# A 16-wide cross attention recast in 32-row and 32-column strips of TensorE

### What does this kernel compute?

```python
def _L2_xattn_ref(q, k, v, Wq, bq, Wk, bk, Wv, bv, Wo, bo):
    import jax, jax.numpy as jnp
    import numpy as np
    import math
    B, S, D, H = (2, 512, 256, 16)
    DK = D // H
    bs = q.shape[0]
    qh = (q @ Wq.T + bq).reshape(bs, -1, H, DK).transpose(0, 2, 1, 3)
    kh = (k @ Wk.T + bk).reshape(bs, -1, H, DK).transpose(0, 2, 1, 3)
    vh = (v @ Wv.T + bv).reshape(bs, -1, H, DK).transpose(0, 2, 1, 3)
    scores = jnp.einsum('bhqd,bhkd->bhqk', qh, kh) / math.sqrt(DK)
    attn = jax.nn.softmax(scores, axis=-1)
    out = jnp.einsum('bhqk,bhkd->bhqd', attn, vh)
    concat = out.transpose(0, 2, 1, 3).reshape(bs, -1, D)
    return concat @ Wo.T + bo

x = x + _L2_xattn_ref(_layernorm(x), ctx, ctx, Wq, bq, Wk, bk, Wv, bv, Wo, bo)   # q: 16x100x256, k and v: 16x361x256
```

### What does the change do?

`cross_attention` is replaced by `narrow_attention`, which computes the same block.

- Queries are projected for four sequences at a time (400 columns) and kept in two copies, for the even and the odd heads, each with the other parity multiplied by zero. A score product contracts over the 32 rows of a pair of heads; the two heads of a unit lie in different 32-row strips, and their products alternate.
- The values are kept in two 32-column versions of each pair of heads, with zeros in place of the other head. For four units at a time (a chunk of 128 features) the output products have 32 columns of values as weights and 100 columns of transposed probabilities moving, and write four strips of 32 partitions. Even and odd heads accumulate in the same strip.
- The sums of the exponentials come from as many products again, with ones in place of the values. `accum_out` is gone. DVE takes the reciprocal of 128x100 sums and multiplies, once for each chunk, and the result is already transposed.
- The maxima are negated by the reduction; the scale is folded into the queries.
- The loop goes two units per step; ScalarE copies the third chunk of the transposed probabilities; GpSimd has only its part of the next layer norm.

```diff
@@ -1312,510 +1312,6 @@
-def cross_attention(k, tag, hd, biased, masked):
-    nc = k.nc
-    pe, act, dve, pool, sp = nc.tensor, nc.scalar, nc.vector, nc.gpsimd, nc.sync
-    ...
@@ -2184,6 +1680,363 @@
+def narrow_attention(k, tag):
+    ...
+    pe, act, dve, sp = nc.tensor, nc.scalar, nc.vector, nc.sync
+    HD, STRIP, SCALE, UNITS, CUNITS = 16, 32, 0.25, 8, 4
+        ...
+        heads8, heads8_loaded = s.plain("head_features")
+        whole = s.ring("whole_weight", 2, [P, DC, D])
+        ctx = s.sb("contextT", [P, DC, S2])
+        parts = s.ring("context_hi_lo", 2, [P, 2, DC, S2 + 1], F32R)
+        parity, q_plain = s.sb("head_parity", [P, 2]), s.ring("queries", 2, [P, GC])
+        q = s.ring("queries_by_parity", QRING, [P, 2, 2, GC], F32R)
+        kT = s.ring("kT", KRING, [P, 2, S2 + 1], F32R)
+        v = s.ring("values_by_parity", 2, [P, KC, D // STRIP, 2 * STRIP])
+        probs, pT = s.ring("probs", 4, [P, 2, S2]), s.ring("probsT", TRING, [P, KC, 2, T])
+        top, ones = s.ring("neg_max", 4, [P, 2]), s.sb("ones_by_parity", [P, 2, STRIP])
+        ...
+        def heads_of(n):
+
+            u = n % UNITS
+            return u // CUNITS, u % CUNITS // 2, (u % 2 * 2, u % 2 * 2 + 1)
+
+
+        def ahead(n, queries, keys, values, context):
+
+            b, r = n // UNITS, n % UNITS
+            if (n + 5) % CUNITS == 0 and (n + 5) % (GB * UNITS) < UNITS and n + 5 < N:
+                queries((n + 5) // UNITS // GB, (n + 5) % UNITS // CUNITS)
+            if 0 <= n + 3 < N and (n + 3) % CUNITS == 0:
+                keys((n + 3) // UNITS, (n + 3) % UNITS // CUNITS)
+            if 0 <= r - 2 < KC and b + 1 < B:
+                values(b + 1, r - 2)
+            if r == 5 and b + 2 < B:
+                context(b + 2)
+
+        def tensor():
+            ...
+            def queries(g, m):
+                bank = one.claim(pe, ("q", g, m))
+                if g == NG - 1 and m == 0:
+                    for c in range(DC):
+                        pe.wait_ge(*k.cur.xnT_done(c))
+                gemm(pe, bank.t[:, 0:GC], [(wq[:, c, m * P:(m + 1) * P], k.xnT[:, c, g * GC:(g + 1) * GC])
+                                           for c in range(DC)]).then_inc(bank.full, 1)
+            ...
+            def scores(n):
+                b, (c, e, strips) = n // UNITS, heads_of(n)
+                turn, cols = b // GB * DC + c, slice(b % GB * T, (b % GB + 1) * T)
+                slot = two.claim(pe, ("scores", n))
+                if n % CUNITS == 0:
+                    if b % GB == 0:
+                        pe.wait_ge(*q_lo.at(2 * (turn + 1)))
+                    pe.wait_ge(*one.emptied(("k", b, c)))
+                for step, (x, y) in enumerate(((0, 0), (0, 1), (1, 0))):
+                    for i, j in enumerate(strips):
+                        rows = slice(j * STRIP, (j + 1) * STRIP)
+                        ins = pe.matmul(slot.t[0:T, i, 0:S2 + 1], q[turn % QRING][rows, x, e, cols],
+                                        kT[(b * DC + c) % KRING][rows, y, :], start=(step == 0), stop=(step == 2))
+                ins.then_inc(slot.full, 1)
+
+            def transposes(n):
+                for half, kcs in enumerate((range(KC - 1), range(KC - 1, KC))):
+                    bank = one.claim(pe, ("pT", n, half))
+                    if half == 0:
+                        pe.wait_ge(*two.emptied(("scores", n)))
+                    for j, kc in enumerate(kcs):
+                        k0, kn = KEY_CHUNKS[kc]
+                        for i in range(2):
+                            ins = pe.transpose(bank.t[0:kn, (2 * j + i) * T:(2 * j + i + 1) * T],
+                                               probs[n % 4][0:T, i, k0:k0 + kn], k.ident[0:T, 0:T])
+                    ins.then_inc(bank.full, 1)
+
+            def heads(chunk):
+                b, c, last = chunk // DC, chunk % DC, chunk * CUNITS + CUNITS - 1
+                bank = one.claim(pe, ("heads", chunk))
+                for half in range(2):
+                    pe.wait_ge(*one.emptied(("pT", last, half)))
+                if c == 0:
+                    pe.wait_ge(*v_zeroed.at(2))
+                    pe.wait_ge(*ones_set.at(3))
+                    for kc in range(KC):
+                        pe.wait_ge(*one.emptied(("v", b, kc)))
+                for col, weight in ((0, lambda kn, kc, j, e: v[b % 2][0:kn, kc, 4 * c + j, e * STRIP:(e + 1) * STRIP]),
+                                    (P, lambda kn, kc, j, e: ones[0:kn, e, :])):
+                    for e in range(2):
+                        for kc, (k0, kn) in enumerate(KEY_CHUNKS):
+                            for j in range(P // STRIP):
+                                n = chunk * CUNITS + e * 2 + j // 2
+                                ins = pe.matmul(bank.t[j * STRIP:(j + 1) * STRIP, col:col + T], weight(kn, kc, j, e),
+                                                pT[n % TRING][0:kn, kc, j % 2, :], start=(e == 0 and kc == 0),
+                                                stop=(e == 1 and kc == KC - 1))
+                ins.then_inc(bank.full, 1)
+            ...
+            for n in range(-UNITS, N + 6, 2):
+                for i in range(2):
+                    if 0 <= n < N:
+                        scores(n + i)
+                if chunk_done(n - 3) >= 0:
+                    heads(chunk_done(n - 3))
+                if last_of(n - 5) >= 0:
+                    k.nxt.tensor(last_of(n - 5), one)
+                for i in range(2):
+                    ahead(n + i, queries, keys, values, lambda b: None)
+                if last_of(n - 3) >= 0:
+                    out(last_of(n - 3))
+                for i in range(2):
+                    if 0 <= n - 2 < N:
+                        transposes(n - 2 + i)
+
+        def scalar():
+            ...
+            def exponents(n):
+                S = two.tile(("scores", n))
+                act.wait_ge(*max_done.at(n + 1))
+                if n >= 4:
+                    act.wait_ge(*one.full(("pT", n - 4, 1)))
+                for i in range(2):
+                    ins = act.activation(probs[n % 4][0:T, i, :], S[0:T, i, 0:S2], ACT.Exp, bias=top[n % 4][0:T, i:i + 1],
+                                         scale=1.0)
+                ins.then_inc(two.free(("scores", n)), 1)
+
+            def transposed(n):
+                key, kn = ("pT", n, 1), KEY_CHUNKS[KC - 1][1]
+                act.wait_ge(*one.full(key))
+                if n >= TRING:
+                    act.wait_ge(*one.full(("heads", (n - TRING) // CUNITS)))
+                act.activation(pT[n % TRING][0:kn, KC - 1], one.tile(key)[0:kn, 0:2 * T]
+                               .rearrange("p (i t) -> p i t", t=T), ACT.Copy).then_inc(one.free(key), 1)
+            ...
+        def vector():
+            ...
+            def queries(g, m):
+                turn, key = g * DC + m, ("q", g, m)
+                qp, tile = q_plain[turn % 2], q[turn % QRING]
+                dve.wait_ge(*one.full(key))
+                if turn == 0:
+                    dve.wait_ge(*bq_loaded.at(1))
+                if turn >= 2:
+                    dve.wait_ge(*q_lo.at(2 * (turn - 1)))
+                dve.tensor_scalar(qp[:], one.tile(key)[:, 0:GC], bq[:, m:m + 1], None, ALU.add
+                                  ).then_inc(one.free(key), 1)
+                for e in range(2):
+                    dve.wait_ge(*q_hi.at(2 * turn + e + 1))
+                    dve.scalar_tensor_tensor(out=tile[:, 1, e, :], in0=qp[:], scalar=parity[:, e:e + 1],
+                                             in1=tile[:, 0, e, :].bitcast(F32), op0=ALU.mult, op1=ALU.subtract
+                                             ).then_inc(q_lo.tick(), 1)
+
+            ...
+            def values(b, kc):
+                kn, key = KEY_CHUNKS[kc][1], ("v", b, kc)
+                by_head = lambda t: t.rearrange("p (a e d) -> p a e d", e=2, d=HD)
+                dve.wait_ge(*one.full(key))
+                if kc == 0 and b >= 2:
+                    dve.wait_ge(*one.full(("heads", DC * (b - 2) + DC - 1)))
+                if kc == 0 and b == 0:
+                    dve.wait_ge(*bv_loaded.at(1))
+                    dve.wait_ge(*v_zeroed.at(2))
+                dve.tensor_tensor(v[b % 2][0:kn, kc].rearrange("p a (s d) -> p a s d", d=HD)[:, :, 0::3, :],
+                                  by_head(one.tile(key)[0:kn, 0:D]), by_head(bv[0:kn, :]), ALU.add
+                                  ).then_inc(one.free(key), 1)
+
+            def maxima(n):
+                dve.wait_ge(*two.full(("scores", n)))
+                if n >= 4:
+                    dve.wait_ge(*two.emptied(("scores", n - 4)))
+                dve.tensor_reduce(top[n % 4][0:T, :], two.tile(("scores", n))[0:T, :, 0:S2], AX.X, ALU.max, negate=True
+                                  ).then_inc(max_done.tick(), 1)
+
+            def transposed(n):
+                key, kn = ("pT", n, 0), KEY_CHUNKS[0][1]
+                if n >= TRING:
```

(41 more changed lines are left out.)

589 lines of the change are left out of this document (134 added, 455 removed).

### What does the profiler show before the change?

One profiled execution on the slowest core, in us unless ns is written; L12 is line 12 of the kernel. 1 busy time (PEld: TensorE's weight loads), 2 busy tenths in 40 slices (PEclk: granted clock), 3 DMA queues, 4 the chain that ended last, 5 costly groups with the idle time before them and its releaser, 6 DMA issues. The chain is left out here.

```text
span 4183.3 us, 59882 instructions
## 1 busy us (share of the span) xinstructions
PE 3366.6 (80%) x21894; PEld 2624.4 (63%) x21894; DVE 2265.2 (54%) x5590; ACT 1472.4 (35%) x4550; POOL 720.8 (17%) x544
## 2 busy tenths in 40 slices
PE   6996584878999996687888986853883869999996
PEld 3664473656777774455888884652772657777774
DVE  4666203656666666423777774752434764455553
ACT  1211132434444444111333333421531445455452
POOL 2331102001222221000111110013003002222231
PEclk9997797779999997888899998965996989999998
DMA  2001481001000000000000000012311010000000
GB/s 79 1 1 63 129 269 29 1 27 40 9 13 9 13 5 22 36 0 20 15 12 12 12 5 10 1 62 70 117 49 44 1 45 15 8 12 12 8 5 24
DMA packets 94129, 136.44 MB, mean 33 GB/s; under 512 B 14898, under 2 KB 72186, under 8 KB 93712
## 3 DMA queue, kind: packets, MB, share of 16 engines
q1 hardware_dynamic: 87696, 124.65, 9.4%
q0 software_dynamic: 6144, 7.96, 0.7%
HBM read 116.44 MB, written 18.02 MB: 32 GB/s over the span
## 5 line engine op out<-in xcount | busy, mean ns | idle before, releaser
L2185 POOL TENSOR_TENSOR probs<-probs,softmax_small 100x722 f32<-100x722 f32 x256 | 356.0, 1391 | 958.8 <-DVE softmax_small L2126 958.8
L380 PE MATMUL bank<-Wv_hi,context_hi_lo 128*128 128x512 f32 (+3 forms) x960 | 323.8, 383 | 64.3 <-DVE context_hi_lo L2062 36.0
L1125 ACT ACTIVATE probs<-scores,softmax_small 100x100 f32<-100x100 f32 (+2 forms) x720 | 240.5, 361 | 279.7 <-DVE softmax_small L1151 279.7
L380 PE MATMUL bank<-context_hi_lo,Wk_hi 128*128 128x362 f32 x1152 | 323.8, 362 | 2.9 <-DVE values L2101 2.0
L244 POOL TENSOR_TENSOR rstd<-rstd,minus_half 100x4 f32<-100x4 f32 x56 | 56.8, 1014 | 1159.8 <-DVE rstd L231 1159.5
L1596 ACT ACTIVATE probs<-scores,softmax_small 100x361 f32<-100x361 f32 x256 | 141.7, 559 | 323.7 <-DVE softmax_small L1717 323.7
L2033 ACT ACTIVATE probs<-probs,softmax_small 100x361 f32<-100x361 f32 x256 | 150.8, 591 | 290.1 <-DVE softmax_small L2115 290.1
L380 PEld LDWEIGHTS bank<-Wv_hi,context_hi_lo 128*128 128x128 f32 (+1 forms) x960 | 174.4, 185 | 105.3 <-issue 46.2
L1497 PE MATMUL bank<-values,probsT 128*100 128x64 f32 (+1 forms) x1536 | 175.0, 270 | 50.3 <-DVE probsT L1729 50.2
L1497 PEld LDWEIGHTS bank<-values,probsT 128*100 128x100 f32 (+1 forms) x1536 | 170.1, 186 | 66.2 <-DVE heads_out L1741 45.6
L380 PEld LDWEIGHTS bank<-context_hi_lo,Wk_hi 128*128 128x128 f32 x1152 | 194.8, 190 | 25.5 <-DVE values L2101 3.9
(11 more groups left out here) (387 smaller groups left out, 7805.0 us busy)
## 6 DMA issues: line engine op xcount, KB each, us to landing
w<-in_L_ffn_W SPq DMA_DIRECT2D x32, 1024.0 KB, 7.0
contextT<-in_ctxT SPq DMA_DIRECT2D x64, 361.0 KB, 3.0
w<-in_L_ffn_moe_w SPq DMA_DIRECT2D x16, 1024.0 KB, 9.3
L_expert_in<-zero SPq DMA_DIRECT2D x8, 500.0 KB
expert_in<-L_expert_in SPq DMA_DIRECT2D x8, 500.0 KB
L_expert_out<-expert_out SPq DMA_DIRECT2D x8, 500.0 KB
L_xattn_Wq<-in_L_xattn_Wq SPq DMA_DIRECT2D x2, 1024.0 KB
L_xattn_Wo<-in_L_xattn_Wo SPq DMA_DIRECT2D x2, 1024.0 KB
```

Of the source, the lines that this page charges most:

```text
L380: ins = pe.matmul(out, lhsT, rhs, start=(i == 0), stop=(i == len(pairs) - 1))
L1125: ins = act.activation(p[0:n, h, 0:n], S[:, h // 4, h % 4, :], ACT.Exp, bias=sm[0:n, 1, h:h + 1], scale=0.25, accum_out=sm[0:n, 2, h:h + 1])
L2185: pool.tensor_tensor(p, p, small[n % 5][0:T, 3, :].unsqueeze(2).broadcast_to([T, 2, S2]), ALU.mult).then_inc(normalised.tick(), 1)
```

### How fast was the old version?

| | us |
|---|---|
| median of 3 executions | 4187.19 (4186.46 to 4192.65) |
| the profiled execution, its own time | 4184.65 |
| its span in the trace | 4183.3 |
| PE (TensorE matmul) busy in the span | 3366.6 (80%) |
| PEld (TensorE weight load, beside PE) busy | 2624.4 (63%) |
| DVE busy | 2265.2 (54%) |
| ACT (ScalarE) busy | 1472.4 (35%) |
| POOL (GpSimd) busy | 720.8 (17%) |
| first and last exponential of the changed stage start at | 1996.1 and 2525.9 |

### What was expected?

TensorE was taken to bound the changed stage (PE busy 474.90 of 535 us). The terms 50 - 7 + 6 + 45 gave 94 us less, 4093 us, predicted as 4090 us, range 4045 to 4145.

### Did it help?

Faster: a run takes 3.1% less time than it did.

| | us |
|---|---|
| median of 4 executions, before | 4187.08 (4186.46 to 4192.65) |
| median of 4 executions, after | 4060.04 (4054.54 to 4065.84) |
| ratio after to before | 0.9694, 95% interval 0.9676 to 0.9712 |
| span of the profiled execution, before and after | 4183.3, 4053.2 |

What follows compares the result with a forecast made beforehand.

Steps and rivals of the forecast that it cites:

- scores: Score products on TensorE in alternating row strips: 0.66 us in place of 1.05 for each unit, 50 us saved over 128 units.
- outputs with sums: Output products on TensorE, 96 per chunk with the sums, at 45 ns each: 4.3 us per chunk, a loss of 7 us.
- small terms: Fewer query instructions and no transposes of the outputs: perhaps 0.4 us saved for each sequence, 6 us.
- idle time: PE's 60 us idle: less DVE work, GpSimd off the chain, two units per step; 45 us regained, slow clock included.
- the transposes: Six transposes per unit on PE, 0.48 us, were said to stay, with no term in the sum.
- The way to the other side: 32-column output products don't overlap, 85 ns each: 8.2 us per chunk, 29 us slower in sum, 4216 us; slower 0.04.

### Why was the prediction right, and which of its terms were not?

The forecast was 4090 us (4045 to 4145), faster with a chance of 0.93. The measured 4060.04 us lies in the range, at a ratio of 0.9694 (0.9676 to 0.9712): 128 us saved where 94 were forecast. The direction and the bottleneck held: PE is still the busiest engine of the stage, and with 43 us of its work taken away, in the kernel without the sums, the distance from the first to the last score product was 31 us shorter. Of the four terms of the sum (scores, outputs with sums, small terms, idle time) three were wrong, and a fifth, the transposes, was put at nothing. Two gains were taken too small and two losses not foreseen; that the time fell inside the range is in part luck, as these errors partly cancelled.

**The main cause.** The gain comes from TensorE working on four 32-row or 32-column strips at once: four products start within some 20 ns in the trace. At full clock the twelve score products of two units went from 2.10 to 0.69 us (1.41 x 64 steps = 90 us), and the output products of four units, with the sums added, from 4.08 to 2.22 us (1.9 x 32 chunks = 60 us). Over the whole stage, slow stretches included, PE's time for the scores fell from 154 to 53 us and that for the outputs and sums from 154 to 95. Its busy time fell by 145 us in all, while the number of matmul instructions rose from 3810 to 5216. Two runs show the cause and not only its size. With the same output products issued in runs of twelve for one strip, the chunk took 6.2 us and the kernel 4171 us, ratio 0.9973: nearly all of the gain was gone. With all score products in one strip, still 32 rows each, twelve took 2.17 us and the kernel 4132 us, ratio 0.9887. By the distance from the first score product to the last, the two losses are 107 and 80 us; together they exceed the 128 us by which that distance fell with the change (531.0 to 403.4). Whether they add up in one kernel was not tried.

**Scores: forecast 50 us, measured 90 at full clock and 101 over the stage.** The price came from a stage with 64-row strips, where six products took 0.66 us, and was carried over for each unit. For a unit by itself it was right: six products in two 32-row strips took 0.67 us. With 32 rows four products run together, but only when two units stand side by side, and then twelve took 0.69. The forecast had read "two units per step" as cover for waits and not as what fills the other two strips. With one unit per step the kernel took 4095 us, ratio 0.9792: PE was busy 41 us longer, and idle 96 us against 94.

**Outputs and sums: forecast 7 us lost, measured 58 saved.** The step that failed is the price of a 32-column product, taken as 45 ns, between the 56 ns seen with two strips and half of that. It is 23 ns at full clock, close to a fourth of the 86 ns between starts in one strip, and 31 ns in the mean of the stage (2.98 us for 96), as the granted clock over these products was often low: one chunk took 3.84 us at 0.55, another 2.22 at 1.00. The estimate mixed a two-strip price into a four-strip one. The doubled count of products, the worry of the forecast, costs little: without the 48 products for the sums the kernel took 4022 us, ratio 0.9625, so the sums cost about 30 us, not 69.

**Idle time and clock: forecast 45 us regained, measured 11 us lost.** DVE lost 119 us and GpSimd 74 us of work in the stage, as the forecast had read from the diff, and PE's idle time still rose from 83 to 94 us, at a granted clock of 0.89 after 0.90. In the steady part, from which the forecast's 60 us of idle time were read, it rose from 58 to 79 us. Work taken from an engine shortens a wait only where that work is in the wait's chain. The largest wait, 44 us, is of the transposes on a PSUM bank which the keys hold until ACT has done four exponentials and DVE its part of the keys. PE's own part of each step shrank and this chain did not, so PE reaches the wait sooner. The run with all score products in one strip shows it: PE was busy 133 us longer (474.93 against 342.18), nothing was changed on the other engines, and PE's idle time fell from 94 to 44 us. With the transposes and their copies moved ahead of the projections the kernel took 4040 us, ratio 0.9668 (0.9650 to 0.9686), and 49 us of waits of the projections on the copied probabilities took the place of that wait. This term failed in sign.

**Transposes: forecast unchanged, measured 20 us more.** "The transposes stay" put them at nothing, and their number did stay; but PE's time for them rose from 71 to 92 us. Twelve took 1.15 us where nothing waits, against twice 0.48 before, with 186 ns from the last transpose to the first product in a 32-row strip. Part of the rest belongs to the waits inside the group. No run separates the two.

**Small terms: forecast 6 us, measured 5.5.** In the traces PE's time for the query products and the transposes of the outputs fell from 16.5 to 11.0 us. This term held.

**The way to the other side** was that the 32-column products would not overlap at all, 8.2 us for a chunk and 4216 us. They do overlap, but the run with twelve output products for one strip in a row shows how near this was: a chunk takes 6.2 us and the whole change is worth 0.3%.

The Trainium skill, in "TensorEngine Tiling (Array Packing)", section "Tiling Modes", says that different tiles can execute weight loads and matmuls in parallel, and names four tiles for 32 rows and four for 32 columns. The traces agree, with four starts within some 20 ns. In "TensorE: Matmul & The Clock Gate", section "Why this matters for your kernels", the Trainium skill says that a single product with 32 rows takes as long as one with 128 and that the gain is the concurrency of tiles. The run with one strip agrees, 2.17 us against 2.10 for twelve.

What stays open: what the work taken off DVE and GpSimd is worth alone. No run undid it by itself.

### What carries over to other kernels?

Price a strip product as the distance between starts in one strip divided by the number of strips that are filled at the same time, and add some 0.2 us for each group of products (an estimate: twelve scores took 0.69 us and not 12 x 166 / 4 = 0.50, 96 output products 2.22 and not 96 x 86 / 4 = 2.06). Count how many strips the loop really fills: here six score products in two strips took 0.67 us and twelve in four strips 0.69, so the second unit's were nearly free. Go round the strips when issuing; short runs in one strip did no harm (three products), a run of twelve lost most of the overlap. When the bottleneck engine gets quicker, look for the wait that its own work had covered, above all a buffer that a slow chain of other engines gives back, before counting on less idle time.

### What did the runs show of the hardware that was not expected?

- Products start out of program order across strips: in the changed kernel, and in the one whose three products for one strip stood in a row, the sixth score product of the program started as the tenth, in one group with three products of the other strips, and the two kernels took the same time (4060 and 4061 us). In runs of twelve, the first three products of the next strip started before the last three of the run were through. In "TensorE: Matmul & The Clock Gate" (section "Part 3: Packing small matmuls — row/col tiling") the Trainium skill has matmuls start and end strictly in program order; these starts differ from that, and the measurement decides.
- With all score products in one 32-row strip PE was busy 474.93 of 518.90 us, 92% of the stage against 78% in the changed kernel, and the mean granted clock of the stage was 0.81, against 0.89 with four strips and 0.90 before. The reason was not tried.
- A reciprocal of 128x100 on DVE took 0.78 us, more than the 0.26 us of the multiplication of the same size behind it.
